# DLRM tower: ten tables by one-hot matmuls in place of eight, and the Gram products one sample at a time in 128x32 tiles

### What does this kernel compute?

```python
def reference(dense_ctx, ids, tbl_0, ..., tbl_26, W_top1, b_top1, W_top2, b_top2, W_top3):
    e = jnp.stack([tbl_0[ids[:, 0]], tbl_1[ids[:, 1]], ...], axis=1)  # (2048, 27, 128)
    dot = jnp.einsum('bnd,bmd->bnm', e, e)
    z = dot.reshape(2048, 27 * 27)[:, idx]     # the 351 pairs i < j
    h = jnp.concatenate([z, dense_ctx], axis=1)        # (2048, 367)
    h = jnp.maximum(h @ W_top1 + b_top1, 0.0)          # 367 -> 512
    h = jnp.maximum(h @ W_top2 + b_top2, 0.0)          # 512 -> 256
    return h @ W_top3                                  # (2048, 1)
```

### What does the change do?

Ten tables are looked up by one-hot matmuls and 17 are gathered, in the last pair too. One-hots are compared straight with the int32 ids, which come in two halves with a semaphore each. A sample's slot in `embT` is 27 columns, and each sample has a Gram matmul of its own, 32 columns of weights against 26, put into one of four column groups of the array; a tile fills two PSUM banks of 16 x 26 columns, and each is copied once, all 128 partitions, one by VectorE and one by ScalarE. The row moves and lookups use four PSUM banks of their own. Loads of tables and of the first layer's weights are cut in a part of rows that 16 divides and the rest.

```diff
-NM = 8
+NM = 10
...
-ACT_ONEHOTS = (5, 7)
-LOOK_TABLES, TR_TABLES = 2, 4
-TR = [range(a, min(a + TR_TABLES, NG)) for a in range(0, NG, TR_TABLES)]
...
+ACT_ONEHOTS = (3, 6, 9)
+LOOK_TABLES = 2
+LOOK = NM // LOOK_TABLES
+
+TR = [range(0, 4), range(4, 8), range(8, 12), range(12, 15), range(15, 17)]
 NT = len(TR)
...
-EVERY = Jobs(NM // LOOK_TABLES, [0, 1, 0, 0], NT)
...
-FINAL = Jobs((NM - len(LATE)) // LOOK_TABLES, [0, 1], NT + 1)
...
+
+
+JOBS = LOOK + TILES * NT
+EMB_BANKS = 4
+BANK = [k % EMB_BANKS for k in range(JOBS)]
+BY_DVE = LOOK * [0] + TILES * [0, 1, 0, 1, 0]
+DVE_JOBS = sum(BY_DVE)
+ACT_JOBS = JOBS - DVE_JOBS
+
+IDS = [range(0, OH), range(OH, NM)]
+
...
 Q, G = 4, 32
-GS = 8
+GS = 16
 STEPS = G // GS
 SHIFTS, RUN = NF // 2, 9
...
-SLOT = 32
-GM = (Q - 1) * SLOT + NF
+SLOT = NF
+COLS = 32
...
         ids_b = sb("ids_b", [P, NM, W], I32)
-        ids_f = sb("ids_f", [P, NM, W], F32)
         onehot = sb("onehot", [P, OH, CH, W], F32R)
-        embT = sb("embT", [P, TILES, P, SLOT], F32)
...
 
-        emb_ps = [ps(f"emb_ps{k}", [P, 512]) for k in range(2)]
-        gram_ps = [ps(f"gram_ps{k}", [P, 2, 512]) for k in range(2)]
+        emb_ps = [ps(f"emb_ps{k}", [P, 512]) for k in range(EMB_BANKS)]
+        gram_ps = [ps(f"gram_ps{k}", [P, 512]) for k in range(STEPS)]
...
-        def block_views(t, s, q):
-
-            src = gram_ps[s % 2][q * 32:q * 32 + NF, :, 0:4 * Q * NJ].rearrange("i h (g c) -> i h g c", g=4)
-            return (sb_view(blocks, t * NJ * G + GS * s, [[4, 2], [1, 4], [G, NJ]], q * 32, NF),
-                    src[:, :, :, q * NJ:(q + 1) * NJ])
...
+        def row_views(t, k):
+
+            n = len(TR[k])
+            return (sb_view(embT, t * (P * SLOT + COLS - NF) + TR[k][0], [[1, n], [SLOT, P]]),
+                    emb_ps[BANK[row_job(t, k)]][:, 0:n * P].rearrange("d (f b) -> d f b", f=n))
...
+        def load_in_two(eng, dst, src, landed):
+
+            n = src.shape[0]
+            for a, b in ((0, n // 16 * 16), (n // 16 * 16, n)):
+                if a < b:
+                    eng.dma_start(dst[a:b, :], src[a:b, :]).then_inc(landed, 16)
+
+        def block_views(t, s):
+
+            src = gram_ps[s][:, 0:GS * NJ].rearrange("p (g j) -> p g j", g=GS)
+            return sb_view(blocks, t * NJ * G + GS * s, [[1, GS], [G, NJ]]), src
...
+            def load_ids(p, h):
+
+                a, b = IDS[h].start, IDS[h].stop
+                src = ids_mm[a:b, bass.ts(p, W)]
+                sp.dma_start(ids_b[:, a:b, :], src.partition_broadcast(P)).then_inc(s_ids[h], 16)
+
+            def ids_read(p, h):
+
+                if isinstance(p, int) and p == 0:
+                    done = IDS[h].stop
+                    sp.wait_ge(onehot_act, sum(f < done for f in ACT_ONEHOTS))
+                    sp.wait_ge(s_onehot, done - sum(f < done for f in ACT_ONEHOTS))
+                else:
+                    sp.wait_ge(s_onehot, p * NM - len(ACT_ONEHOTS) + IDS[h].stop)
...
                 if not last:
-                    sp.wait_ge(s_ids, p + 1)
-                    load_ids(p + 1)
+                    ids_read(p, 0)
+                    load_ids(p + 1, 0)
...
                         load_idx(p + 1, t)
+                        if t == 0:
+                            ids_read(p, 1)
+                            load_ids(p + 1, 1)
...
+                act.wait_ge(s_ids[f >= OH], 16)
+                if f >= OH:
+                    act.wait_ge(emb_filled, (f - OH) // LOOK_TABLES + 1)
                 for c in range(CH):
-                    nc.scalar.activation(onehot[:, f % OH, c, :], ids_f[:, f, :], ACT.Abs,
+                    nc.scalar.activation(onehot[:, f % OH, c, :], ids_b[:, f, :], ACT.Abs,
...
-                for q in range(Q):
-                    last = nc.scalar.activation(*block_views(t, s, q), ACT.Copy)
-                last.then_inc(gram_act, 1)
+                nc.scalar.activation(*block_views(t, s), ACT.Copy).then_inc(gram_act, 1)
...
-                jobs = FINAL if last else EVERY
-                for k in range(EVERY.look):
-                    if k < jobs.look and not jobs.by_dve[k] and not (first and k == 0):
-                        move_lookup(p, k)
-                    if not first and k < 2:
-                        layers(p - 1, k)
+                for k in range(LOOK):
+                    move_lookup(p, k)
+                    if not first and k == 0:
+                        layers(p - 1, 0)
+                    if not first and k == 2:
+                        layers(p - 1, 1)
                 for t in range(TILES):
-                    for k in range(jobs.tr):
-                        if not jobs.by_dve[jobs.look + t * jobs.tr + k]:
-                            move_rows(p, jobs, t, k)
+                    for k in range(NT):
+                        if not BY_DVE[row_job(t, k)]:
+                            move_rows(p, t, k)
                     if not first:
                         layers(p - 1, 2 + t)
-                    for s in range(1, STEPS, 2):
-                        if last and t and s == STEPS - 1:
-                            last_layers("z", 0)
-                        keep_blocks(p, t, s)
+                    if last and t:
+                        last_layers("z", 0)
+                    keep_blocks(p, t, 1)
                 if not last:
                     move_z(p, 0)
...
             def make_onehot(p, k):
 
+                dve.wait_ge(s_ids[k >= OH], (p + 1) * 16)
+
                 if k >= OH:
-                    dve.wait_ge(emb_filled, p * EVERY.all + (k - OH) // LOOK_TABLES + 1)
+                    dve.wait_ge(emb_filled, p * JOBS + (k - OH) // LOOK_TABLES + 1)
                 else:
-                    past(dve, emb_filled, (p - 1) * EVERY.all + (k + NM - OH) // LOOK_TABLES + 1)
+                    held = max(f for f in range(NM) if f % OH == k)
+                    past(dve, emb_filled, (p - 1) * JOBS + held // LOOK_TABLES + 1)
...
-                    last = nc.vector.tensor_scalar(onehot[:, k % OH, c, :], ids_f[:, k, :], row_of[:, c:c + 1], None,
+                    last = nc.vector.tensor_scalar(onehot[:, k % OH, c, :], ids_b[:, k, :], row_of[:, c:c + 1], None,
...
-            def move_lookup(p, k):
-                dve.wait_ge(emb_filled, p * EVERY.all + k + 1)
-                nc.vector.tensor_copy(*lookup_views(k)).then_inc(emb_dve, 1)
-
...
-                last.then_inc(gram_dve, 1)
+                nc.vector.tensor_copy(*block_views(t, s)).then_inc(gram_dve, 1)
...
             make_onehot(0, 0)
+            make_onehot(0, 1)
             split_low(0)
-            make_onehot(0, 1)
             split_low(1)
-            dve.wait_ge(s_idsb, 16)
-            nc.vector.tensor_copy(ids_f[:, 2:, :], ids_b[:, 2:, :]).then_inc(s_ids, 1)
-            dve.wait_ge(s_ids, 1)
-            for k in range(2, NM):
-                if k >= OH:
-                    split_low(k)
+            make_onehot(0, 2)
+            split_low(2)
...
-                    if k == 1:
-                        convert_ids(p + 1)
-                    if k == 2 and not first:
-                        make_onehot(p + 1, 0)
-                        make_onehot(p + 1, 1)
+                for k in range(LOOK):
+                    if not first and OH + k * LOOK_TABLES < NM:
+                        for f in range(LOOK_TABLES):
+                            make_onehot(p, OH + k * LOOK_TABLES + f)
+                if not last:
+                    make_onehot(p + 1, 2)
+                    make_onehot(p + 1, 3)
                 for t in range(TILES):
-                    for k in range(jobs.tr):
-                        if jobs.by_dve[jobs.look + t * jobs.tr + k]:
-                            move_rows(p, jobs, t, k)
+                    for k in range(NT):
+                        if BY_DVE[row_job(t, k)]:
+                            move_rows(p, t, k)
                     if t:
                         turn(p, 0)
-                    for s in range(0, STEPS, 2):
-                        keep_blocks(p, t, s)
-                        if first:
-                            make_onehot(p + 1, (t * STEPS + s) // 2)
-                        elif not last and s == 0:
-                            make_onehot(p + 1, 2 + t)
+                    if not last:
+                        make_onehot(p + 1, t)
+                    keep_blocks(p, t, 0)
                 turn(p, 1)
...
+            def bank_free(p, job):
+
+                before = [j for j in range(job) if BANK[j] == BANK[job]]
                 if before:
-                    wait_moved(pe, p, jobs, before[-1])
+                    wait_moved(pe, p, before[-1])
...
             def lookup(p, k):
 
-                bank_free(p, EVERY, k)
+                bank_free(p, k)
+                if not (isinstance(p, int) and p == 0):
+
+                    pe.wait_ge(s_onehot, p * NM - len(ACT_ONEHOTS) + max(OH, (k + 1) * LOOK_TABLES))
...
                 step = t * STEPS + s
 
```

(161 more changed lines are left out.)

56 lines of the change are left out of this document (14 added, 42 removed).

### What does the profiler show before the change?

One profiled execution on the slowest core, in us unless ns is written; L12 is line 12 of the kernel. 1 busy time (PEld: TensorE's weight loads), 2 busy tenths in 40 slices (PEclk: granted clock), 3 DMA queues, 4 the chain that ended last, 5 costly groups with the idle time before them and its releaser, 6 DMA issues.

```text
span 453.9 us, 8416 instructions
## 1 busy us (share of the span) xinstructions
PE 372.9 (82%) x2740; PEld 345.7 (76%) x2740; DVE 305.8 (67%) x719; ACT 183.3 (40%) x304; POOL 303.8 (67%) x317
## 2 busy tenths in 40 slices
PE   0652555799998999899988998999989998998577
PEld 0642555698987899689978996989878996997376
DVE  3565505989768886888688968797688867435250
ACT  1117630542444334632455146424443345435152
POOL 5777605777677767777777777777777776777300
PEclk9966865999999999999999999999999999999599
DMA  4645693422125921293225421441269221222100
GB/s 110 179 162 179 173 81 59 131 53 58 38 54 70 133 49 47 60 92 99 53 51 83 111 56 48 79 122 46 53 63 120 69 53 46 55 52 54 29 1 0
DMA packets 28189, 34.85 MB, mean 77 GB/s; under 512 B 12975, under 2 KB 21815, under 8 KB 28174
## 3 DMA queue, kind: packets, MB, share of 16 engines
q1 hardware_dynamic: 18190, 14.19, 20.4%
q0 software_dynamic: 9984, 20.47, 16.7%
HBM read 34.63 MB, written 0.01 MB: 76 GB/s over the span
## 4 chain that ended last, share of the span: by engine, by line
PE 54%; DVE 13%; DMA 12%; ACT 8%; issue 7%; SPq 5%; POOL 1%; POOLq 0%; ACTq 0%; DVEq 0%
PE gram_ps L649 19%; PE emb_ps L622 16%; PE mlp_ps L675 8%; DVE blocks L503 6%; DMA blocks<-in_tbl 6%; PE mlp_ps L683 5%; ACT blocks L395 5%; DMA ids_b<-in_ids_mm 3%; PE gram_ps L639 3%; ACT embT L369 3%; SPq L276 2%; DMA rows<-in_tbl,idx 2%; DVE turned L512 2%; DVE onehot L486 1%; DVE z L527 1%
## 5 line engine op out<-in xcount | busy, mean ns | idle before, releaser
L331 POOL DMA_INDIRECT rows<-in_tbl,idx x304 | 295.9, 973 | 117.5 <-DMA rows<-in_tbl,idx 86.9
L622 PE MATMUL emb_ps<-onehot,parts 125*128 125x256 f32 x960 | 130.2, 297 | 33.9 <-ACT parts L349 20.6
L622 PEld LDWEIGHTS emb_ps<-onehot,parts 125*128 125x128 f32 x960 | 124.6, 202 | 35.8 <-ACT parts L349 21.4
L486 DVE TENSOR_SCALAR onehot<-ids_f,row_of 128x256 fp32r<-128x256 f32 x464 | 143.9, 383 | 9.2 <-PE emb_ps L622 8.6
L649 PE MATMUL gram_ps<-embT 128*123 128x104 f32 x1024 | 124.6, 281 | 23.5 <-DVE embT L496 11.4
L649 PEld LDWEIGHTS gram_ps<-embT 128*123 128x123 f32 x1024 | 119.6, 195 | 31.8 <-DVE embT L496 12.7
L395 ACT ACTIVATE blocks<-gram_ps 27x208 f32<-27x208 f32 x128 | 67.8, 530 | 99.2 <-PE gram_ps L649 98.0
L503 DVE COPY blocks<-gram_ps 27x208 f32<-27x208 f32 x128 | 65.9, 515 | 46.9 <-PE gram_ps L649 45.2
L380 ACT ACTIVATE h<-mlp_ps,b_sb 128x256 f32<-128x256 f32 x42 | 17.6, 471 | 68.1 <-PE mlp_ps L675 53.6
L365 ACT ACTIVATE embT<-emb_ps 128x512 f32<-128x512 f32 x22 | 24.1, 1098 | 46.1 <-PE emb_ps L622 46.1
L496 DVE COPY embT<-gram_ps 128x512 f32<-128x512 f32 x32 | 31.7, 1032 | 13.5 <-PE gram_ps L639 13.4
(11 more groups left out here) (46 smaller groups left out, 144.6 us busy)
## 6 DMA issues: line engine op xcount, KB each, us to landing
ids_b<-in_ids_mm SPq DMA_DIRECT2D x7, 1024.0 KB
rows<-in_tbl,idx POOLq DMA_INDIRECT x304, 2.5
turned<-in_tbl SPq DMA_DIRECT2D x4, 500.0 KB
h<-in_tbl SPq DMA_DIRECT2D x2, 500.0 KB
blocks<-in_tbl SPq DMA_DIRECT2D x2, 500.0 KB
ids_b<-in_ids_mm SPq DMA_DIRECT2D x1, 768.0 KB
w_sb<-in_W_top SPq DMA_DIRECT2D x1, 512.0 KB
idx<-in_ids SPq DMA_DIRECT2D x16, 13.5 KB, 1.6
```

What stands on the lines that cost most here:

```text
L331: pool.indirect_dma_start(rows[:, t, n, :], None, tables[f], bass.IndirectOffsetOnAxis(idx[:, t, f:f + 1], 0), engine_sem=gathers_written) ...
L486: last = nc.vector.tensor_scalar(onehot[:, k % OH, c, :], ids_f[:, k, :], row_of[:, c:c + 1], None, ALU.is_equal)
L622: last = nc.tensor.matmul(emb_ps[k % 2][:, m * W:(m + 1) * W], parts[0:MP, f, part, c * D:(c + 1) * D], onehot[0:MP, f % OH, c, :], start= ...
```

### How long did it take before?

| what | before |
|---|---|
| median of 3 runs | 455.84 us |
| the profiled execution, its own time and its span | 455.73 us, 453.9 us |
| busy TensorE, VectorE, ScalarE, GpSimd | 372.9, 305.8, 183.3, 303.8 us |
| busy in the stretch 201 to 248 us, TensorE, VectorE, GpSimd | 43.97, 36.97, 35.73 of 47 us |
| granted TensorE clock in that stretch, and from 60 to 107 us | 1.00 and 0.80 of full speed |
| one-hot lookups (L622): instructions, TensorE busy | 960, 130.2 us |
| Gram products (L649): instructions, TensorE busy | 1024, 124.6 us |
| row transposes (L639), the group into `gram_ps` | 240, 32.2 us |
| Gram blocks copied by ScalarE (L395) and VectorE (L503) | 67.8 and 65.9 us |
| chain that ended last: TensorE, VectorE, DMA, ScalarE | 54%, 13%, 12%, 8% |

### What was expected?

GpSimd's gathers and TensorE were both taken to bound each 48.3 us pair. A pair of 45.3 us gave -21 us over seven pairs, with -3 at the start and -1 in the last pair; forecast 434 us, range 412 to 508.

### What happened to the run time?

New time over old: 0.919, so faster.

The kernel took 418.59 us after the change (median of 4 runs, 417.49 to 419.41) against 455.47 us before: a ratio of 0.919, 95% interval 0.9164 to 0.9217, or 37 us less. The forecast was 434 us.

The account below looks back on a forecast made before the run.

Parts of the forecast that it names:

- GpSimd and TensorE both bound a pair: Repeated pair of tiles, 48.3 us: 38 gathers take 47.5 us on GpSimd, TensorE is busy 43.97 of 47 us.
- The Gram guess: Gram products of a tile: 256 small matmuls, partly overlapping, at 20 ns, 5.1 us a tile, -5.5 us a pair.
- The strongest way to the other side: Gram matmuls do not overlap and cost 40 ns each, 10.2 us a tile, ending near 510 us; slower had chance 0.41.
- The pair: Repeated pair of tiles: 48.3 + 4.0 (lookup) - 0.5 (transposes) - 5.5 (Gram) - 1.0 (copy waits) = 45.3 us.
- VectorE's one-hots: One-hots for two more tables, 5.0 us a pair on VectorE, paid by smaller block copies and off the path.
- waits for block copies: In each repeated pair, waits for the Gram block copies shrink, -1.0 us.
- The sum: Whole kernel: -21 us over seven pairs, -3 us at the start, -1 us in the last pair; 434 us predicted.
- The last pair: Last pair: three more lookups +12 us, eight late gathers with transposes and waits gone -8, Gram -5: -1 us.
- The start: Start of the kernel: a shorter wait for ids, partly eaten by two more table loads, -3 us.
- the wait for the next pair's ids: At the start, VectorE's 15.5 us wait for the whole next block of ids, row moves queued behind it, shrinks.

### Why was the prediction right on the side and short in size?

The forecast was faster, 434 us with a range of 412 to 508; the time fell from 455.5 to 418.6 us, by 37 us where 434 meant 21. The main cause of what was measured is double.

A little under half is the cut of the table loads in 112 and 13 rows: that edit, with the same cut of the first layer's weights, made alone in the kernel before, took it to 438.6 us, and undone in the kernel after it gave 436.0 us.

The other 20 us need the Gram products in four column groups: with the same small matmuls in an order that keeps neighbours in one group the changed kernel took 461.3 us, 43 us more and longer than the kernel before. Going round the groups is worth 6.0 us a pair (45.2 against 51.2), and the change spends some 3.5 of them on a fifth lookup in each pair of tiles, in place of four gathers and their transposes. How the 20 us divide between the Gram form, the fewer copies, the fewer gathers and the ids in halves is open: no run put one of these alone into the kernel before.

- **GpSimd and TensorE both bound a pair.** The forecast said that 38 gathers of 1.25 us made 47.5 of a pair's 48.3 us, so that neither bound could fall alone. In the steady loop that is right: with eight tables and 19 gathers, all else as changed, the last four pairs took 47.1 to 48.8 us, TensorE waiting up to 3.2 us for rows (the granted clock was 0.93 there), while ten tables and 17 gathers run at 45.2 us. Over a whole launch it is not, as some rows had been gathered ahead and the first three pairs of the loop took 46.3, 42.8 and 44.8 us. The total is the same, 419.9 us, as two tables less save 8.5 us of the start and 3 us of the end.
- **The Gram guess.** 20 ns was guessed for a small instruction; it is 15 to 16 ns, so a pair's two tiles went from 15.8 to 8.0 us, -7.8 where -5.5 was summed. In sequence in one group it is 29.6 ns, the 30 ns that the forecast had scaled from the columns of the weights. The strongest way to the other side, 40 ns each, added a fixed cost on top and no overlap; neither holds.
- **The pair.** 45.3 us was forecast and 45.2 us measured, but two errors cancel, which is luck. 48.3 + 4.0 - 0.5 - 7.8 gives 44.0 us; TensorE does not reach it, since it now waits some 0.9 us for one-hots before the third lookup, and 0.5 to 0.9 us for row moves before the last transposes of a tile. The forecast took VectorE's one-hots to stay off the path and expected another 1.0 us back from waits for block copies. Of these, 0.5 us in each tile was already in the 7.9 us that it took for a tile, so most of that 1.0 us was counted twice.
- **The sum.** The terms as written, -21 us for seven pairs, -3 and -1, give 431 us; 434 comes out with six pairs, -18 us. The six pairs behind the first gained 18.5 us.
- **The last pair.** About -1 us was forecast; it took 65.8 us after and 65.9 us before. The terms behind it are near too: three lookups cost 12 us, and waits of 2.2 and 4.1 us for late gathers are gone. Pauses of TensorE in and just behind the Gram products, 6.0 us in all, were not in the forecast and eat what else was saved.
- **The start: the step that failed.** The forecast gave it -3 us; it gained 17.7 us. It named the wait for the next pair's ids as what shrinks, and took the two extra tables as the price. With VectorE's cast of the ids moved behind its row moves, nothing else changed, the kernel before took 453.4 us, 2 us less: pair 0 ended 6.0 us earlier, but the gathers did not, and TensorE waited for them in the last pair (8.9 us in place of 6.3). Two tables more cost 8.5 us at the end of pair 0, more than those 6.0 us. The cut of the loads was in the diff and in no term of the sum, and it alone moved the end of pair 0 from 98.11 to 79.96 us. The rows of the kernel before had shown that there was something to win: 156 GB/s at a DMA share of 0.57, with ScalarE waiting 3.4 to 3.5 us for each table and splitting it in 1.06 us, so that a table landed only every 4.5 us. With the cut it lands every 2.7 us, at a share of 0.86.

An earlier start counts in the kernel before only as far as the gathers start earlier too, for its end follows its last gather by 30 to 31 us: last gather at 423.5 us and end at 453.9 us; with the later cast 420.1 and 450.7; with the cut loads 405.9 and 437.0. In pair 0 GpSimd has its one long gap, 16.9 us, until 71.4 us; with the later cast it ends at 70.9 us, with the cut loads at 55.8 us. The timeline has the row indices for the next gathers issued at 63.4 us, behind the 1 MB of ids issued at 54.2 us, and the gap ends once the ids have landed. So the size of the block of ids may still matter through the gathers, by a way that the forecast did not name; no run loads the ids in halves alone.

That 112 + 13 rows are faster than 125 is not because two transfers are in flight: with 63 + 62 rows, again two transfers, a table landed every 7.2 us, and the kernel took 455.8 us. The Trainium skill, "DMA: Bandwidth & Descriptors", section "Why a DMA increments its semaphore by 16 and not by 1", says that a transfer uses the largest number of engines up to 16 that divides its slowest dimension, and, on the hardware queue that these loads use, the lowest-numbered ones. By that rule 125 rows go to 5 engines, 112 to 16, 13 to 13, 63 to 9 and 62 to 2, and the fullest engine carries 25 rows, 7 + 1 = 8, or 7 + 31 = 38. The runs agree in order and, where engines are few, in size: 38/25 is 1.5, and 7.2/4.5 us is 1.6. With 8 rows it would be 1.4 us by the same scale, an estimate from that page's rule, and 2.7 us was measured, where the DMA share is near full and gathers and ids share it. The traces here do not list which engine carried which row, so the count of engines itself is the skill's word.

The Trainium skill, "TensorEngine Tiling (Array Packing)", section "Key Properties", says that tiles work independently, and load weights and multiply in parallel. This trace agrees: 15 to 16 ns an instruction going round four groups, 29.6 ns in one.

### What carries over to other kernels?

Before anything else in a load phase, compare the rate that DMA reaches with its share of busy time, and look at who waits for the loads. Here a share near one half, with an engine waiting for every table, hid 16 to 17 us, and cutting off the rows that 16 does not divide won them with a few lines. Small products that share no operand can go in 32-column tiles, if neighbours in program order change the column group; the same matmuls sorted by group cost twice as much. Where two engines bound a loop, as GpSimd and TensorE did, work freed on one has to be spent on taking work off the other, or it shows as a wait. To price an earlier start, follow the engine that runs without a gap to the end: 6 us won in the first pair that did not move GpSimd's gathers were worth 2 us here.

### What did the runs show of the hardware that was not expected?

- Small matmuls start faster than I had thought: the busiest stretch of the kernel after has 128 Gram instructions in 1.44 us, 11 ns each, of which each streams 26 float32 columns.
- The steady 15 to 16 ns are more than that because TensorE's weight loads pause again and again for 0.16 to 0.2 us with no releaser shown. In the pairs written out, and in the first pass of the loop, the pauses grow. The timeline of the kernel after, weight loads in pair 3, then the matmuls of pairs 0, 1 and 7:

```profile
205.67 0.58 PEld L602 LDWEIGHTS gram_ps<-embT 128*32 128x32 f32 x55 [0.19 <-issue]
206.44 0.30 PEld L602 LDWEIGHTS gram_ps<-embT 128*32 128x32 f32 x20 [0.18 <-issue]
```

```profile
68.95 1.48 PE L602 MATMUL gram_ps<-embT 128*32 128x26 f32 x90 [2.72 <-issue]
...
126.17 1.90 PE L602 MATMUL gram_ps<-embT 128*32 128x26 f32 x120 [2.15 <-issue]
...
388.23 1.31 PE L602 MATMUL gram_ps<-embT 128*32 128x26 f32 x95 [2.35 <-issue]
...
394.05 1.44 PE L602 MATMUL gram_ps<-embT 128*32 128x26 f32 x128 [0.33 <-issue]
...
397.84 1.24 PE L602 MATMUL gram_ps<-embT 128*32 128x26 f32 x123 [1.54 <-issue]
```

  With two more, 1.62 us in pair 0 and 0.85 us in pair 1, they sum to 11.6 us of TensorE's idle time. The page's instruction queue moved 0.29 MB after and 0.13 MB before, so fetching twice as many instructions may be behind it. With the same matmuls sorted by column group that queue moved 0.29 MB too, but an instruction took 29.6 ns, and TensorE's matmuls paused only once, for 0.17 us. So the pauses go with the rate at which instructions are used up and not with their number alone; what they are is not shown.
- 63 + 62 rows are slower than 125 in one transfer, 455.8 against 436.0 us: cutting a load can make it worse.
